# Prefix sums of spilt edges by a scan and five products, equal pairs summed by VectorE, and the first tables moved into the sorting stage

### What is the reference?

```python
edge_index = jnp.stack([src, dst])
h = jnp.maximum(_layernorm(x, axis=-1), 0.0)
# first layer, over the edges
gate = silu(edge_attr @ F1W + F1b) @ F2W + F2b
ei = emb[atom_z[src]]
ej = emb[atom_z[dst]]
gate = gate + (ei * (ej @ adapt)).sum(-1, keepdims=True)
cw = jnp.where(distances < 6.0, 0.5 * (jnp.cos(jnp.pi * distances / 6.0) + 1.0), 0.0)
mj = node_mult[dst]
msg = gate * h[dst] * (cw * mj)[:, None]
agg = segment_sum(msg, src)
logm = jnp.log(jnp.clip(node_mult, 1.0, None))
...
```

### Which lines change?

The spilt edges' prefix sums are laid out block by block with the tiles inside; VectorE adds along the 16 tiles by one scan that restarts at each block, and TensorE forms the result with five products instead of 33. The matrix `low` takes back, with minus one, the edges of an edge's own tile that do not stand ahead of it. The equal pairs of a tile are no longer summed by 16 products in `ahead`; VectorE sums them from `match` (the triangle in `tri4` is turned over for this). The reading of the edge words, all small loads, the layer norm of the nodes, the embedding gather, the product with `adapt` and the writing of the first tables are put into the sorting stage's block. The first records are loaded from ScalarE's queue. The gather stands in GpSimd's queue ahead of the first scatter; the tables stand at the end of the other engines' queues.

```diff
             def ahead(s):
                 pe.wait_ge(s_pre, s + 2)
-                pe.wait_ge(s_match, 4 * (s + 1))
                 if s:
                     pe.wait_ge(s_rank, s)
                 for t in range(SET):
-                    out, at = ps[:, 2, NB * t:NB * t + NB], slice(P * t, P * t + P)
-                    pe.matmul(out, hT[0:NW, s % TR, at], pre[:, s % 2, t, :], start=True, stop=False)
-                    ins = pe.matmul(out, match[:, s % MR, at], c["onesb"][:, 0:NB], start=False, stop=True)
+                    ins = pe.matmul(ps[:, 2, NB * t:NB * t + NB], hT[0:NW, s % TR, P * t:P * t + P], pre[:, s % 2, t, :],
+                                    start=True, stop=True)
                 ins.then_inc(s_ahead, 1)
 
             def spills(s):
@@ -366,14 +364,13 @@
                 pe.wait_ge(s_srank, s + 1)
                 if s > PLACE - SPILL - 1:
                     pe.wait_ge(s_pos, s - (PLACE - SPILL - 1))
-                bank = ps[:, 4, :]
-                pe.matmul(bank[:, 0:NB * S1], c["identb"][:], along(carry_s[:], S1), start=True, stop=False)
-                for t in range(SET):
-                    one = spill[:, s % SR, t, :]
-                    pe.matmul(bank[:, NB * t:NB * t + NB], c["tri"][:], one, start=False, stop=False)
-                    ins = pe.matmul(bank[:, NB * (t + 1):NB * S1], c["onesb"][:], along(one, SET - t), start=False,
-                                    stop=(t == SET - 1))
-                ins.then_inc(s_spilt, 1)
+                one, sums = spill[:, s % SR], along_s[:, s % SR]
+                pe.matmul(ps[:, 4, 0:SET * NB], c["identb"][:], bc(carry_s[:], SET), start=True, stop=False)
+                pe.matmul(ps[:, 4, SET * NB:S1 * NB], c["identb"][:], carry_s[:], start=False, stop=False)
+                pe.matmul(ps[:, 4, 0:SET * NB], low[:], one.rearrange("p b t -> p (b t)"), start=False, stop=False)
+                pe.matmul(ps[:, 4, 0:SET * NB], c["onesb"][:], sums.rearrange("p b t -> p (b t)"), start=False, stop=False)
+                pe.matmul(ps[:, 4, SET * NB:S1 * NB], c["onesb"][:], sums[:, :, SET - 1], start=False, stop=True
+                          ).then_inc(s_spilt, 1)
 
...
+            pe.wait_ge(s_emb, 16 * NB)
+            pe.wait_ge(s_pos, NS)
+            pe.wait_ge(s_rec, 2 * PAIRS)
+            for g, bs in enumerate(by_four):
+                for j, b in enumerate(bs):
+                    ins = pe.transpose(ps[0:G, g, P * j:P * j + P], embn[:, b, :], c["ident"][:])
+                ins.then_inc(s_embT, 1)
+            pe.wait_ge(s_turned, len(by_four))
+            for g, bs in enumerate(by_five):
+                for j, b in enumerate(bs):
+                    ins = pe.matmul(ps[:, g, G * j:G * j + G], embT[:, P * b:P * b + P], adapt, start=True, stop=True)
+                ins.then_inc(s_adapted, 1)
 
...
                 if g == 0 and s >= MR:
-                    act.wait_ge(s_ahead, s - MR + 1)
+                    act.wait_ge(s_within, s - MR + 1)
...
+            for u in range(4):
+                act.dma_start(attrT[:, u, :], a["eaT"][u]).then_inc(s_attr[u], 16)
+            for n in range(FIRST):
+                act.dma_start(rec[:, n, :, 0:RBF], a["ea"][:, 4 * n:4 * n + 4, :]).then_inc(landed[n], 16)
...
+            def pairs(s):
+                dve.wait_ge(s_match, 4 * (s + 1))
+                dve.tensor_reduce(within[:, s % 4, :], match[:, s % MR, :].rearrange("p (t e) -> p t e", e=P), AX, ALU.add
+                                  ).then_inc(s_within, 1)
+
             def ranks(s):
                 dve.wait_ge(s_ahead, s + 1)
                 x, hot = s % LR, hh[:, s % HR, :, NW:]
                 link(dve.tensor_tensor(tmp[:], ps[:, 2, 0:SET * NB].rearrange("p (t b) -> p t b", b=NB), hot, ALU.mult))
                 dve.tensor_reduce(rank[:, x, :], tmp[:], AX, ALU.add).then_inc(s_rank, 1)
                 dve.wait_ge(s_rank, s + 1)
+                dve.wait_ge(s_within, s + 1)
+                link(dve.tensor_tensor(rank[:, x, :], rank[:, x, :], within[:, s % 4, :], ALU.add))
                 link(dve.tensor_scalar(over[:, x, :], rank[:, x, :], float(P), None, ALU.is_ge))
                 link(dve.tensor_scalar(fits[:, x, :], rank[:, x, :], float(P), None, ALU.is_lt))
                 if s >= SR:
                     dve.wait_ge(s_srank, s - SR + 2)
-                dve.tensor_tensor(spill[:, s % SR], hot, bc(over[:, x, :], NB), ALU.mult).then_inc(s_spill, 1)
+                one = spill[:, s % SR]
+                link(dve.tensor_tensor(one, hot.rearrange("p t b -> p b t"), along(over[:, x, :], NB), ALU.mult))
+                dve.tensor_tensor_scan(along_s[:, s % SR].rearrange("p b t -> p (b t)"), reset[:].rearrange("p b t -> p (b t)"),
+                                       one.rearrange("p b t -> p (b t)"), 0.0, ALU.mult, ALU.add).then_inc(s_spill, 1)
 
             def spill_ranks(s):
                 x = s % LR
                 dve.wait_ge(s_spilt, s + 1)
-                link(dve.tensor_tensor(tmp[:], ps[:, 4, 0:SET * NB].rearrange("p (t b) -> p t b", b=NB), spill[:, s % SR], ALU.mult))
+                link(dve.tensor_tensor(tmp[:], by_tile(spill_bank), by_tile(spill[:, s % SR]), ALU.mult))
                 link(dve.tensor_scalar(carry_s[:], ps[:, 4, NB * SET:NB * S1], 255.0, None, ALU.min))
...
             for j in range(4):
-                ins = dve.tensor_scalar(tri4[:, j, :], c["iota"][:], c["part"][:, 0:1], -2.0, ALU.is_le, ALU.mult)
-            ins.then_inc(s_made, 1)
+                dve.tensor_scalar(tri4[:, j, :], c["iota"][:], c["part"][:, 0:1], -2.0, ALU.is_ge, ALU.mult)
+            dve.tensor_scalar(low[:], c["iota"][:], c["part"][:, 0:1], -1.0, ALU.is_le, ALU.mult).then_inc(s_made, 1)
+            link(dve.memset(reset[:], 1.0))
+            link(dve.memset(reset[:, :, 0:1], 0.0))
             dve.memset(upto_c[:], 0.0).then_inc(s_made, 1)
...
                     one_hot(x + 1)
+                if 0 <= x - 2 < NS:
+                    pairs(x - 2)
                 if 0 <= x - 1 < NS:
...
+            link(dve.tensor_reduce(mean[:], feats, AX, ALU.add))
+            link(dve.tensor_scalar(mean[:], mean[:], 1.0 / H, None, ALU.mult))
+            link(dve.tensor_tensor(h, feats, bc(mean[:], H), ALU.subtract))
+            link(dve.tensor_tensor(sq, h, h, ALU.mult))
+            link(dve.tensor_reduce(var[:], sq, AX, ALU.add))
+            dve.tensor_scalar(var[:], var[:], 1.0 / H, 1e-5, ALU.mult, ALU.add).then_inc(s_var, 1)
+            dve.tensor_scalar(logm, mult, 1.0, None, ALU.max).then_inc(s_var, 1)
+            dve.wait_ge(s_emb, 16 * NB)
+            split(link, embn[:], rest[:, :, 0:G], [embp[:, :, G * i:G * i + G] for i in range(2)])
+            dve.tensor_tensor(embp[:, :, 2 * G:], rest[:, :, 0:G], embp[:, :, G:2 * G], ALU.subtract).then_inc(s_embp, 1)
+            dve.wait_ge(s_std, 1)
+            link(dve.reciprocal(mean[:], var[:]))
+            link(dve.tensor_tensor(h, h, bc(mean[:], H), ALU.mult))
+            link(dve.tensor_scalar(h, h, 0.0, None, ALU.max))
+            dve.tensor_tensor(tab0[:, :, 0:H], h, bc(mult, H), ALU.mult)
+            link(dve.tensor_copy(tab0[:, :, H], mult))
+            dve.wait_ge(s_named, len(by_five))
+            split(link, tab0[:], rest, [tab0p[:, :, i, :] for i in range(2)])
+            dve.tensor_tensor(tab0p[:, :, 2, :], rest, tab0p[:, :, 1, :], ALU.subtract).then_inc(s_table0, 1)
...
+            sp.wait_ge(s_embp, 1)
+            sp.dma_start(embs.rearrange("(b p) w -> p b w", p=P), embp).then_inc(s_out, 16)
+            sp.wait_ge(s_table0, 1)
+            sp.dma_start(table0.rearrange("(b p) w -> p b w", p=P), tab0p[:].rearrange("p b i f -> p b (i f)")).then_inc(s_out, 16)
+            sp.wait_ge(s_out, 32)
...
+            pool.wait_ge(s_given, 16 * len(given))
+            for b in range(NB):
+                pool.indirect_dma_start(embn[:, b, :], None, a["emb"],
+                                        bass.IndirectOffsetOnAxis(z[:, b:b + 1], 0)).then_inc(s_emb, 16)
+            pool.wait_ge(s_filled, 16 * (TIMES + 3))
...
-                send(nc, "load_gate", [(w["F1"][:], a["F1"]), (w["F1b"][:], a["F1b2"]), (w["F2"][:], a["F2"]),
-                                       (wins[:], a["wins"].partition_broadcast(P)), (x[:], a["xin"])])
-                with ExitStack() as ctx2:
-                    edge_words(nc, Memory(nc, ctx2), a, meta, hi[:], pad[:], pad2[:])
-                with ExitStack() as ctx2:
-                    bucket(nc, c, ps, Memory(nc, ctx2), a, w, meta, hi, list1, list2, pad[:], pad2[:], wins[:], ncold[:])
+                z, adapt = t1.sb("z", [P, NB], U32), t1.sb("adapt", [G, G])
+                given = [(w["F1"][:], a["F1"]), (w["F1b"][:], a["F1b2"]), (w["F2"][:], a["F2"]),
+                         (wins[:], a["wins"].partition_broadcast(P)), (z[:].bitcast(I32), a["node_type"]),
+                         (mult[:], a["node_vec"]), (adapt[:], a["adapt"]), (x[:], a["xin"])]
```

(145 more changed lines are left out.)

23 lines of the change are left out of this document (12 added, 11 removed).

### What does the profiler show before the change?

How to read it: one execution, slowest core, us unless ns; L and a number is a source line. 1 busy time by engine, 2 the same in 40 slices (tenths; PEclk the granted TensorE clock), 3 DMA queues, 4 the chain that set the end, 5 groups by cost and what they waited for, 6 DMA issues and landing times. The chain is left out here.

```text
span 6938.2 us, 191614 instructions
## 1 busy us (share of the span) xinstructions
PE 4643.0 (67%) x81472; PEld 3869.6 (56%) x81580; DVE 3659.9 (53%) x7759; ACT 2234.8 (32%) x7717; POOL 2636.7 (38%) x2702
## 2 busy tenths in 40 slices
PE   6566666665046664897699489769928755866656
PEld 4344444443035553886588488658825744856556
DVE  4233222332259995775677477567748346444243
ACT  2111111111036663554355355435510424000310
POOL 0444444445436662664366166436630420000000
PEclk7555565555569996997799699779958877978777
DMA  8111111111057673341443234244334433000000
GB/s 294 40 41 41 40 41 41 41 41 47 20 137 206 190 201 112 137 150 70 141 152 135 84 136 149 71 137 156 133 36 155 171 118 97 0 7 2 2 2 9
DMA packets 488144, 656.23 MB, mean 95 GB/s; under 512 B 316480, under 2 KB 370372, under 8 KB 484117
## 3 DMA queue, kind: packets, MB, share of 16 engines
q1 hardware_dynamic: 453461, 595.98, 27.0%
q0 software_dynamic: 33856, 48.44, 2.9%
HBM read 464.16 MB, written 180.09 MB: 93 GB/s over the span
## 5 line engine op out<-in xcount | busy, mean ns | idle before, releaser
L296 POOL DMA_INDIRECT edges<-sb_bk_rec,sb_bk_pos x782 | 750.6, 960 | 1006.3 <-DVE sb_bk_rec L462 654.4
L1587 ACT ACTIVATE sb_at_val<-banks,sb_at_prob 128x49 f32<-128x49 f32 x3800 | 773.5, 325 | 514.7 <-PE banks L1527 500.9
L1626 DVE TENSOR_REDUCE sb_at_tops<-banks 128x1 f32<-128x512 f32 x1000 | 626.0, 659 | 325.0 <-PE banks L1507 302.3
L1483 PE MATMUL banks<-sb_near,sb_at_hotT_d 128*128 128x49 bf16 x11100 | 615.9, 185 | 128.5 <-DMA sb_at_hotT_d<-rows_dst_t 67.1
L1485 PE MATMUL banks<-sb_queryp,sb_at_hotT_s 128*128 128x49 bf16 x11400 | 633.1, 185 | 21.7 <-issue 21.7
L1441 POOL TENSOR_TENSOR sb_at_key<-sb_at_key,sb_at_attr 128x400 f32<-128x400 f32 (+1 forms) x400 | 371.1, 928 | 712.0 <-ACT sb_at_key L1571 621.1
L1483 PEld LDWEIGHTS banks<-sb_near,sb_at_hotT_d 128*128 128x128 fp8e4 x11100 | 565.5, 96 | 132.4 <-DMA sb_at_hotT_d<-rows_dst_t 67.7
L1485 PEld LDWEIGHTS banks<-sb_queryp,sb_at_hotT_s 128*128 128x128 fp8e4 x11400 | 564.7, 96 | 25.2 <-issue 24.7
L1504 PE MATMUL banks<-sb_at_hotT_s,sb_off 128*128 128x512 fp8e4 x1000 | 374.9, 375 | 111.6 <-DVE sb_at_tops L1626 111.6
L487 DVE TENSOR_TENSOR sb_bk_tmp<-banks,sb_bk_spill 128x400 f32<-128x400 f32 x49 | 28.2, 575 | 783.5 <-remote 714.9
L419 ACT COPY sb_bk_hT<-banks 62x512 bf16<-62x512 bf16 x196 | 112.2, 573 | 1004.3 <-DMA sb_words_cut<-ew 591.5
(11 more groups left out here) (636 smaller groups left out, 11492.8 us busy)
## 6 DMA issues: line engine op xcount, KB each, us to landing
sb_at_attr<-attr SPq DMA_DIRECT2D x100, 760.0 KB, 7.3
sb_at_hotT_s<-rows_src_t SPq DMA_DIRECT2D x100, 608.0 KB
sb_at_hot_s<-rows_src SPq DMA_DIRECT2D x100, 608.0 KB
sb_at_hotT_d<-rows_dst_t SPq DMA_DIRECT2D x100, 592.0 KB
edges<-sb_pad SPq DMA_DIRECT2D x95, 460.0 KB, 6.5
sb_gt_rec<-edges SPq DMA_DIRECT2D x25, 1748.0 KB
sb_we_hotT<-rows_dst_t SPq DMA_DIRECT2D x52, 592.0 KB, 4.7
attr<-sb_gt_rec SPq DMA_DIRECT2D x25, 760.0 KB, 13.2
```

The lines of the kernel that those rows point to most:

```text
L296: pool.indirect_dma_start(list1, bass.IndirectOffsetOnAxis(pos[:, t:t + 1], 0), rec[:, k, j, :], None).then_inc(sent[k], 16)
L1483: pe.matmul(ps[:, 0, H1 * j:H1 * j + H1], where, what, start=(n == 0), stop=(n == 2))
L1587: ins = act.mul(val[:, v % VB, j, 0, :], ps[:, 5, H1 * j:H1 * j + H1], prob[:, i % 2, k:k + 1])
L1626: dve.tensor_reduce(tops[:, i % 2, g:g + 1], ps[:, 3 + x % 2, 0:P * len(RG[g])], AX, ALU.max).then_inc(s_top, 1)
```

### What were the times without the change?

| | |
|---|---|
| Time, median of 3 | 6929.53 us (6924.53 to 6935.41) |
| Profiled execution, its own time | 6939.81 us |
| Its span in the trace | 6938.2 us |
| TensorE (PE) busy | 4643.0 us, 67% |
| TensorE weight loads (PEld) | 3869.6 us, 56% |
| VectorE (DVE) busy | 3659.9 us, 53% |
| ScalarE (ACT) busy | 2234.8 us, 32% |
| GpSimd (POOL) busy | 2636.7 us, 38% |
| Granted TensorE clock, mean | 0.774 |

### Did it help?

New time over old: 0.9674, so faster.

The changed kernel takes 6701.85 us (6693.62 to 6720.45, 4 runs) against 6930.21 us: the ratio is 0.9674, with a 95% interval of 0.9652 to 0.9697. That is 228 us less where 590 were forecast, and the time lies above the stated range of 6180 to 6540 us.

A forecast was written before the change was run, and what follows sets the result against it. TensorE was taken to set the sorting stage's pace, with GpSimd's 20 us a step the next floor. Savings of 480 us in steps, 100 in tables and 8 in loads made some 590 us less: 6340 us, between 6180 and 6540.

The forecast's parts named there:

- The largest term of the forecast: Spill products in each sorting step: five products of 25 to 400 columns take about 1.7 us in place of 10.9.
- The saving in the step: Sorting stage: TensorE's step falls by about 11.5 us, from 36.5 to 25; some 42 full steps give 480 us.
- the 10.9 us were a stall which does not shrink with the number of products: Case of less gain at the spill products: a step falls by about 6 us, time near 6580 us; no separate chance.
- The 16 products of the pair sums: Ranks in each sorting step: 16 products in place of 32 take some 2.2 us instead of 4.5.
- VectorE's additions are hidden, since it waited 17 us: Sorting step: VectorE's added sum, scan and small addition, together near 3.6 us, fit in its 17 us wait.
- its strongest way to a slower kernel: VectorE's added sum ahead of the prefix sums delays each step: some 7000 us; slower at all had chance 0.02.
- The first tables, 100 us less: Behind the sorting stage: layer norm, embedding and first table run on other engines while GpSimd drains, saving 100 us.
- The head of the stage, 8 us less: Start of the sorting stage: merged loads give some 8 us.
- The sum: Whole kernel: steps, tables and merged loads together give 590 us less, 6340 us.
- a step of 20 us in place of 25: Case of more gain in the sorting stage: the step reaches GpSimd's 20 us floor, time near 6170 us; no separate chance.

### Why was the prediction wrong?

**The main cause.** The largest term of the forecast took the 10.9 us between the first spill product and VectorE's start for work of TensorE, to fall to 1.7 us with five products and bring a step from 36.5 to 25 us. Most of it was not work. While GpSimd's scatters run, TensorE's results reach the other engines many microseconds late. With three quarters of the scatters left out and nothing else changed, the kernel before needs 3.4 us for the same 33 products, and its step falls from 35.2 to 21.7 us. The changed kernel's step falls from 31.5 to 20.9 us in the same way. So these twelve of a step's sixteen scatters cost 13.5 us of each step before and still 10.6 us after. The time from the first spill product to VectorE's start did fall as forecast, from 10.9 to 1.2 us, but the step did not fall with it. The spill products are now through before the delay sets in, and the results behind them are held instead: pair products shown done at 825.0 reach an idle ScalarE at 828.30, and the gate's first product, shown done at 826.1, reaches it at 831.84. Keeping GpSimd busy with other work in place of the scatters left the step at 21.7 us, so it is the scatters and not its occupation.

**The saving in the step** was forecast at 11.5 us and measured at 3.7 (35.2 to 31.5). The runs take it apart into three parts. The five products save 4.3 us where 9.2 were forecast: the kernel before with only that part took 6751.8 us and a step of 30.9 us, and with the 33 products put back into the changed kernel its step went from 31.5 to 35.9 us and its time to 6895.0. The 16 products taken from the ranks save 2.1, and VectorE's new sum costs 2.7. The forecast had named the possibility that the 10.9 us were a stall which does not shrink with the number of products, and had put a saving of 6 us a step and 6580 us on it. That was the nearer of its cases. Its mechanism was right for most of the 10.9 us, and its saving was still too high.

**The 16 products of the pair sums** were to save some 2.2 us a step, and that size was about right. The kernel with both of TensorE's savings, and VectorE's pair sum moved to the end of the step, has a step of 28.8 us, 2.1 less than the 30.9 of the kernel with the five products alone. In the changed kernel nothing of it is seen, because the sum that replaces these products costs more where it stands.

**VectorE's additions are hidden, since it waited 17 us.** This step failed, beside that of the spill products. Their sizes were right: the sum of 2048 elements was put at 2.4 us and took 2.286, the scan 0.991. But the idle time stood ahead of the spilt ranks, and the sum stands elsewhere, between ScalarE's last pair tile and the prefix sums with which TensorE starts its next step. TensorE's wait for these sums went from 0.2 us a step to 3.0 (106.2 us in 35 steps). With the sum put last in the step the kernel took 6584.7 us, a step 28.8 us and the wait 0.4 us, so the sum cost 2.7 us a step where nothing was forecast. The forecast had described this delay as its strongest way to a slower kernel; the mechanism was there, but it did not outweigh what left TensorE. The Trainium skill, in "VectorE: DVE Perf Modes", section "The perf-mode tier table", has the reduction without any faster mode, whatever the type. The trace agrees: 608 elements of bf16 took 0.786 us and 2048 took 2.286, or 1.04 ns for each element more.

**The first tables, 100 us less**, were about right. From the end of the sorting stage to the gate stage's first load 181.7 us became 80.8, which is 100.9 less. The tables' work runs only in part while GpSimd still drains. The last scatter's row ends 24.4 us ahead of the stage's end (1647.3 and 1671.7) where it was 12.0 before (1783.0 and 1795.0), so some 12 us of the gain went back into the sorting stage.

**The head of the stage, 8 us less**, was wrong in sign. The first positions are written at 145.75 us instead of 119.81. With the pair sum last they came at 132.40 and with the five products alone at 119.03, so about half of the 26 us is the pair sum's place. The rest was not taken apart. The first scatter comes only 3.2 us later (156.58 instead of 153.36), since before it waited for the lists to be filled.

**The sum.** The sorting stage gave 123 us where 488 were forecast, and the tables 101 where 100 were. Over 42 steps 3.7 us would be 155 us. At the last but one writing of the positions 148 us had been gained; the last one came 44.6 us behind it instead of 12.3, and so 116 us were left. That loss at the end was in no term of the forecast. One of the forecast's sums was off as well: a step of 20 us in place of 25 would by its own terms have been 210 us less than 6340, or 6130, and not 6170.

### What carries over to other kernels?

Where a reader of TensorE's results sits idle long after the products' rows have ended, the time between is not the price of the products; look for what else runs in that stretch, and compare with a stretch of the same trace in which it does not run (here the first 150 us, before the first scatter, had a step of 19.8 us). Idle time of an engine pays for added work only if the work is put where that idle time is: ask what waits for the next instruction behind it. When work comes off the queue that seems longest, count how much of the step is left with the suspected disturbance taken away, before multiplying a saving by the number of steps. And a part of a change that seems to bring nothing can be a gain and a loss that cancel: here 2.1 us saved on TensorE and 2.7 lost by the place of VectorE's sum.

### What did the runs show of the hardware?

Indirect scatters issued by GpSimd (128 rows of 368 bytes each, one every 1.27 us) delay what other engines see of TensorE's results, by 3 to 12 us in the steps shown, although DMA is busy to only 18% of its time and GpSimd's own rows look normal. A full DMA alone does not do it: with 400 GB/s moving and no scatter yet, the 33 spill products were read after 3.3 us. It is seen at its barest near the end of the changed kernel's stage, when TensorE has little left to do. Two small products were issued at 1615.21 and 1615.29, and VectorE, idle for 15.44 us, took their result at 1623.98:

```profile
1615.21 0.22 PE L380 MATMUL banks<-sb_bk_coldb,sb_tri_bf 128*128 128x16 bf16 x1
1615.29 0.17 PE L381 MATMUL banks<-sb_bk_coldb,sb_ones_bf 128*128 128x16 bf16 x1
```

```profile
1623.98 0.18 DVE L547 COPY sb_bk_upto_c<-banks 128x16 f32<-128x16 f32 x1 [15.44 <-remote]
```

The last scatter's row ended at 1617.18 and its packets at 1618.1. From there to 1623.9 no packet moved and no engine was busy, as the row shows (five busy times of zero, then clock, DMA share and GB/s), and still the readers were not released. So the delay can outlast the scatters by more than 5 us, and it is not a contest with data that are moving at that moment:

```profile
1618.10:1623.90 5.80, 0.00 (x0) 0.00 (x0) 0.00 (x0) 0.00 (x0) 0.00 (x0) 0.50 0.00 0
```

Nor does every scatter bring it. In a usual step the first five or so pass without it: in the changed kernel scatters run from 817.50, and ScalarE still takes the transposes of 823.01 at 823.68. And during the last burst, from 1627.90 to 1647.3, ScalarE took TensorE's results for the tables without delay (products from 1638.59 on, five of a group read at 1640.96 and then every 2.1 us). What tells these stretches apart was not found.

While scatters run, TensorE's queue also shows 0.7 us from one small instruction to the next, where products of this size otherwise follow each other in 0.13 us (the kernel before, from 801.53). In the timeline of the changed kernel the last rank products of a step stand 1.4 us apart, with a weight load between each two:

```profile
804.62 0.18 PE L358 MATMUL banks<-sb_bk_pre,sb_bk_hT 37*128 37x25 bf16 x1 [1.74 <-issue]
805.33 0.10 PEld L358 LDWEIGHTS banks<-sb_bk_pre,sb_bk_hT 37*128 37x128 bf16 x1 [1.99 <-issue]
806.04 0.18 PE L358 MATMUL banks<-sb_bk_pre,sb_bk_hT 37*128 37x25 bf16 x1 [1.24 <-issue]
```

The Trainium skill, in "Perfetto Trace Analysis", section "DMA Instruction — SWDGE (GPSIMD)", says that the end shown for such an instruction is that of writing its descriptors, not that of moving its data. The trace agrees, though the difference is small here: in the kernel before the last scatter's row ends at 1783.02, and 32 packets of it still move from there to 1784.0, as the DMA view of that stretch says:

```profile
DMA packets 32, 0.05 MB, mean 48 GB/s; under 512 B 16, under 2 KB 16, under 8 KB 32
```

None moves from 1784.0 to the stage's end at 1795.00, so the rest of these 12 us is not the transfer's.
